# A recurrent kernel's engine loop: three blocks of 64 steps in its body, and the last 64 steps written out

## What was changed

On PE, DVE, ACT and SP the loop over blocks 0 to 14 has 5 iterations instead of 15, and its body holds three blocks one after the other. On PE, DVE and ACT the loops of the last block are gone: its 64 steps stand in the list one after the other, with constants in all their waits. SP's loop over the last block stays. The instructions that compute are the same ones in the same order.

```diff
+    TRIP = 3 if (NB - 1) % 3 == 0 else 1
...
-            with sp.Fori(0, NB - 1) as n:
+            def block_loads(n):
...
+            with sp.Fori(0, (NB - 1) // TRIP) as trip:
+                for n in range(TRIP):
+                    block_loads(trip * TRIP + n)
...
-            with dve.Fori(0, NB - 1) as n:
+            def block_steps(n):
...
-            with dve.Fori(0, NCH // 2) as i:
+            with dve.Fori(0, (NB - 1) // TRIP) as trip:
+                for n in range(TRIP):
+                    block_steps(trip * TRIP + n)
+            for i in range(NCH // 2):
...
-            with act.Fori(0, NB - 1) as n:
+            def block_gates(n):
...
-            with act.Fori(0, NCH) as i:
+            with act.Fori(0, (NB - 1) // TRIP) as trip:
+                for n in range(TRIP):
+                    block_gates(trip * TRIP + n)
+            for i in range(NCH):
...
-            with pe.Fori(0, NB - 1) as n:
-                for t in range(TB):
-                    step(n * TB, t, n + 1, PLAN[t])
-            with pe.Fori(0, NCH) as i:
+            with pe.Fori(0, (NB - 1) // TRIP) as trip:
+                for n in range(TRIP):
+                    for t in range(TB):
+                        step((trip * TRIP + n) * TB, t, trip * TRIP + n + 1, PLAN[t])
+            for i in range(NCH):
```

## The computation

```python
def cell(h, x):                       # h: [4, 1024], x: [4, 1024], one of 1024 steps
    gi = x @ W_ih + b_ih              # W_ih: [1024, 3072], does not need h
    gh = h @ W_hh + b_hh              # W_hh: [1024, 3072], needs the h of the step before
    i_r, i_z, i_n = split(gi, 3); h_r, h_z, h_n = split(gh, 3)
    r = sigmoid(i_r + h_r); z = sigmoid(i_z + h_z)
    n = tanh(i_n + r * h_n)
    return (1 - z) * n + z * h

hs = scan(cell, cond, x)              # every h is kept: [4, 1024, 1024]
out = x + routed_ffn(hs)              # 8 experts of rank 128, the best 2 of each token
```

## Where the time went without the edit

| | |
|---|---|
| timed runs, median of 3 | 10521.09 us (10520.68 to 10523.95) |
| the profiled execution | 10528.88 us, of which the trace spans 10527.1 us |
| first stage: inputs, weights, projection of block 0 | 0 to about 150 us |
| blocks 0 to 14 of the recurrence | about 150 to 8984 us |
| last block of the recurrence | about 8984 to 9580 us |
| feed-forward layer | about 9580 to 10527 us |
| PE busy | 10330.0 us (98% of the span) |
| DVE busy | 5471.8 us (52%) |
| ACT busy | 1279.3 us (12%) |

### Profiler output for the unedited kernel

The page is one execution under the profiler, slowest core; times in us unless marked ns, Lnnn a source line. Parts: engine busy times, 40 slices in busy tenths (PEclk is TensorE's granted clock), DMA queues, the critical chain, the costliest instruction groups (busy, mean ns, idle before and its releaser), DMA issues. The chain is left out here.

```text
span 10527.1 us, 516114 instructions
## 1 busy us (share of the span) xinstructions
PE 10330.0 (98%) x224296; PEld 5969.7 (57%) x224320; DVE 5471.8 (52%) x29233; ACT 1279.3 (12%) x4704; POOL 44.3 (0%) x63
## 2 busy tenths in 40 slices
PE   7999999999999999999999999999999999988999
PEld 4555555555555555555555555555555555554444
DVE  4555555555555555555555555555555555553111
ACT  2111111111111111111111111111111111001110
POOL 0000000000000000000000000000000000000000
PEclk9999999999999999999999999999999999999999
DMA  6111111111111111111111111111111111002111
GB/s 143 38 39 41 36 42 37 40 39 40 40 39 39 37 42 38 41 39 39 39 40 39 37 41 37 40 41 39 39 40 37 38 42 37 16 10 82 48 51 45
DMA packets 997464, 443.60 MB, mean 42 GB/s; under 512 B 507680, under 2 KB 978720, under 8 KB 994080
## 3 DMA queue, kind: packets, MB, share of 16 engines
q1 hardware_dynamic: 992352, 397.12, 14.9%
q0 software_dynamic: 2752, 12.61, 0.4%
HBM read 325.66 MB, written 83.89 MB: 39 GB/s over the span
## 5 line engine op out<-in xcount | busy, mean ns | idle before, releaser
L437 PE MATMUL gh_ps<-w_hh_parts,h_parts 128*12 128x288 bf16 (+1 forms) x196608 | 8368.4, 327 | 121.2 <-DVE h_parts L362 61.0
L437 PEld LDWEIGHTS gh_ps<-w_hh_parts,h_parts 128*12 128x12 bf16 x196608 | 4804.5, 88 | 3392.5 <-DVE h_parts L362 380.8
L311 DVE STREAM_TRANSPOSE gh<-gh_ps 128x288 f32<-128x288 f32 (+1 forms) x2048 | 1192.5, 582 | 2530.5 <-PE gh_ps L437 2530.5
L456 PE MATMUL gi_ps<-x_t,w_ih_tile 128*32 128x256 f32 x24576 | 1658.3, 381 | 49.6 <-DMA w_ih_tile<-in_L_cond_W_ih 49.6
L408 ACT ACTIVATE gate<-pre 128x24 f32<-128x24 f32 (+1 forms) x2048 | 470.4, 230 | 7205.4 <-DVE pre L324 7205.4
L456 PEld LDWEIGHTS gi_ps<-x_t,w_ih_tile 128*32 128x32 f32 x24576 | 741.5, 111 | 637.9 <-DMA w_ih_tile<-in_L_cond_W_ih 56.3
L317 DVE TENSOR_REDUCE gh_sum<-gh 128x36 f32<-128x108 f32 (+1 forms) x2048 | 651.9, 318 | 71.0
L332 DVE TENSOR_TENSOR r_cand<-h_cand,gate 128x12 f32<-128x12 f32 (+1 forms) x2048 | 360.3, 176 | 610.5 <-ACT gate L408 610.5
L344 DVE TENSOR_TENSOR zn<-one_minus_z,cand 128x12 f32<-128x12 f32 (+1 forms) x2048 | 360.3, 176 | 428.7 <-ACT cand L411 427.8
L411 ACT ACTIVATE cand<-cand_in 128x12 f32<-128x12 f32 (+1 forms) x2048 | 441.7, 216 | 1112.9 <-DVE cand_in L335 1112.9
L759 PE MATMUL ps_u<-ht,wa 128*128 128x512 f32 x1024 | 449.4, 593 | 0.4
(11 more groups left out here) (75 smaller groups left out, 1189.7 us busy)
## 6 DMA issues: line engine op xcount, KB each, us to landing
w_ih_tile<-in_L_cond_W_ih SPq DMA_DIRECT2D x1548, 128.0 KB, 2.7
gi_scratch<-gi_stage SPq DMA_DIRECT2D x384, 128.0 KB, 1.9
gi<-gi_scratch SPq DMA_DIRECT2D x128, 384.0 KB, 4.6
x_raw<-in_x SPq DMA_DIRECT2D x272, 64.0 KB, 2.0
h_scratch<-h SPq DMA_DIRECT2D x512, 32.0 KB, 1.5
h_raw<-h_scratch SPq DMA_DIRECT2D x8, 2048.0 KB, 7.3
x_nat<-in_x SPq DMA_DIRECT2D x8, 2048.0 KB, 11.7
out<-y_out SPq DMA_DIRECT2D x64, 256.0 KB, 2.0
```

The source lines that it names most:

```text
L311: nc.vector.transpose(gh[k][:, :, :, :], ps[k][sp_][:, 0:GATES * n * Q].rearrange("p (q c i) -> p q c i", q=GATES, i=Q))\
L437: ins = nc.tensor.matmul(ps[k_out][t % 2][j * Q:j * Q + SPLIT * B, 0:GATES * (o1 - o0) * Q], h_parts[:, (t - 1) % 2, c, :, :].rearrange("p ...
L456: ins = nc.tensor.matmul(ps_i[m % 2][j * Q:(j + 1) * Q, 0:COLS], w_i[m % WR][:, c, j * Q:(j + 1) * Q], x_t[:, c, :, :].rearrange("p t b -> ...
```

## Expected

PE, busy 98% of the span, was taken as the bound, with pauses at branches back and a PE-DVE round trip in the last block. Savings of 32 + 37 + 11 = 80 us gave 10521 - 80 = 10441 us, range 10429 to 10463.

## Timing with the edit

New time over old: 0.9924, so faster.

The changed kernel takes 10443.23 us (median of 4 runs, 10437.45 to 10445.52), the kernel before beside it 10521.96: a ratio of 0.9924 with a 95% interval from 0.9912 to 0.9936. The forecast was 10441. The profiled execution went from 10528.88 to 10445.52 us, 83.4 less. Line 317 of the changed kernel is line 311 of before. The first line of the fence is of before, over blocks 0 to 14; the others are of the changed kernel: blocks 0 to 14, the seam between blocks 0 and 1 (now inside a body), the seam between blocks 2 and 3 (a branch back), and the last block. Columns as in rows 4.

A forecast was written before the change was run, and what follows sets the result against it.

The forecast's parts named there:

- The main loop's branches: Blocks 0 to 14: ten branches back fewer at 3.2 us each, 32 us gained (27 to 35).
- The allowance for the first step behind a branch: Main loop: 0.1 to 0.4 us added per branch back for the clock's effect on the step behind it.
- The last block's branches: Last block: seven branches back fewer, steps of 8.7 instead of 14.0 us, 5.3 each, 37 us gained.
- The waits: Last block, DVE: waits for ACT on the arithmetic instruction save 0.09 us at two places a step, 11.5 us.
- The row of another stage: First stage: line 290, waiting for two constants, starts 0.03 us after ACT ends; used to price the last block's waits.
- Cost at nothing: Items taken as 0 us: DVE's and ACT's last-block branches, other register instructions, longer lists, SP's loop, ACT's table load.
- Longer lists: Instruction queue: PE already fetches every instruction each time it runs, so a body three times as long costs 0.
- the branches alone: Rival, both loops: only the branches count and the constants change nothing; 69 us gained, 10452 us; chance 0.17.
- The block's head: Rival, main loop: the pause belongs to the block's head, so ten pauses stay; 48 us gained, 10473 us; chance 0.06.
- Nothing came back: Denies the rival that remaining branches or straight lists pause anew for about half the gain: 10481 us; chance 0.06.
- A cheap branch: Rival: the branch costs little and the standstill has an unseen cause that stays; 10519 us, no change; chance 0.04.
- the clock was not taken back: Denies the rival that PE, packed closer, loses granted clock: 10530 us or more at 0.99; chance 0.03.

The follow-up runs named there:

- the kernel with twice the branches: Kernel before, with PE's loop over the last block cut into 16 iterations of 4 steps instead of 8 of 8: 10489.88 us (1 run).
- the swapped run: Changed kernel, with the two waits ahead of lines 338 and 350 written in the other order, DVE's own chain before ACT: 10434.00 us.

## Afterwards

### Why the prediction was right, and where not

The forecast came out within some 2 us, and that is in part luck: one term was 1.4 us too large and the other two together some 2 too small, and the first stage, which the sum left out, varies by 12 us between the profiles.

**The main loop's branches**: 32 us forecast, 30.6 measured for blocks 0 to 14. The seam was read rightly: 11.8 us over a branch on the mean of 14 before, 8.7 inside a body. The allowance for the first step behind a branch had the wrong sign. Behind a branch that step takes 9.0 to 9.5 us, 9.24 on the mean before; behind the seams inside a body it takes 9.53, all ten times. So it gives 0.3 us back, and a branch costs 2.8, which would make 28. The missing 3 came from elsewhere: the 62 steps between the first and the last of a block take 567.6 us before and in most blocks of the changed kernel, but 566.9 in the third block of each body, five times. It is so in every kernel here whose DVE, ACT and SP loops are tripled and whose waits stand as before, and not where PE's loop alone is tripled; the cause stays open.

**The last block's branches**: 37 us forecast. The kernel with registers on DVE and no branch on PE takes 551.0 instead of 588.4, 37.4 less, one DVE branch still in it. The size was right, its reason not: "a branch back costs a pause" failed in the kernel with twice the branches, which has none. What costs is the body that is fetched again: the prediction had read that fetch, but asked by it only what longer lists would cost. And some 2.3 to 2.5 of the 5.3 us were the place of the loop's head in PE's list, which the two pauses of rows 6 showed and the prediction did not ask about.

**The waits**: 11.5 us forecast; 551.0 - 538.5 = 12.5 measured, with some 1 us for DVE's branch in it, and steps of 8.52 us as forecast. The row of another stage, the same form of wait, had the right price. For the main loop the prediction did not ask about these waits; the expectation of the swapped run did, with under 3 us, and was wrong: 17 us were to be had.

**Cost at nothing**: that DVE's and ACT's branches lie beside PE's was put down for the last block, and held: before, its steps over a branch took 13.8 to 14.0 us where DVE branched too, and 13.7 to 14.5 where it did not. For the main loop the sum spoke of PE and had DVE's 3.17 us in its rows; PE's loop alone would have gained nothing and the others a third, which is shown now and was not said. Longer lists cost nothing, as forecast: a list without any loop runs best.

**The rivals**: the branches alone do not make the gain, since steps went from 8.70 to 8.52 us with the waits. The block's head is not the cause: seams inside a body have it and take 8.7 us. Nothing came back: PE's four pauses are those of the four branches that stayed. A cheap branch is half true, for a body that stays in place. And the clock was not taken back: it rose in the last block.

### What to carry to other kernels

Where a loop of long straight steps is latency-bound, read the distance between two runs of the same line across the branch back and where the list runs straight on: the difference is what the loop costs, and it must be removed on every engine that branches there, since the pauses hide behind one another. On PE a body of 1536 instructions was as good as no loop, so try a shorter body before a longer one; for the other engines no run shows such a size. Where one engine waits for another and for itself, put the late wait on the instruction that does the work, by the order in which the two are written: here the late one first where both waits are constants, and last where they are registers.

### What the runs showed of the hardware that was not expected

A branch back on PE cost nothing with a body of 1536 matmul and weight-load instructions, and 2.8 to 5.3 us with one of 3072 or more; moving the loop's head by 64 instructions was worth 2.3 us at each branch. 64 semaphore increments in a row held PE up for 8.7 us. With everything written out, PE was busy for 8717.97 of 8732 us, and the granted clock still stood at 1.00 (columns as in rows 2):

```profile
180.00:8912.00 8732.00, 8717.97 (x206632) 5153.40 (x206628) 4954.15 (x26894) 982.38 (x4185) 0.00 (x0) 1.00 0.16 39
```
